# Dependency records per block instead of per tensor in a fused attention and feed-forward layer

## What was changed

Each large tensor gets a list of `Buf` records in place of one: lnxT, lnx2T and the V tensors one for each 128 tokens, Q, K and rT one for each pair of heads, and each P tensor one for each block of 128 keys. Every operation names only the records of the blocks it touches. Memory, instructions, their order within each engine and the arithmetic are the same; only semaphore waits differ.

```diff
-            Pa, BPa = self.sb(g3, f"P{si}a", [128, TT * 512], BF16)
+            Pa, _ = self.sb(g3, f"P{si}a", [128, TT * 512], BF16)
...
+            Psets.append((Pa, [self.k.buf(f"P{si}a{t}") for t in range(TT)],
+                          Pb, [self.k.buf(f"P{si}b{t}") for t in range(TT)]))
...
+                xdeps = [BxTl[tc * 4 + i] for i in range(4)]
...
-                        reads=[BWqk, BxT], writes=[self.Bps[psj]], inc=(dc == 7))
+                        reads=[BWqk] + xdeps, writes=[self.Bps[psj]], inc=(dc == 7))
...
-                        reads=[self.Bps[psj]], writes=[BdstT])
+                        reads=[self.Bps[psj]], writes=[Bdl[hp]])
...
-                            reads=[Bpb, BVA], writes=[self.Bps[psj]],
+                            reads=[Bpl[sc], BVAl[sc]], writes=[self.Bps[psj]],
...
-                            reads=[BKT, Brhs_q], writes=[self.Bps[psj]], inc=not bd)
+                            reads=[BKTl[hp], qd], writes=[self.Bps[psj]],
+                            inc=not bd)
...
-                            reads=[self.Bps[psj]], writes=[Bpb])
+                            reads=[self.Bps[psj]], writes=[Bpl[sc]])
...
-                                reads=[Bpb], writes=[Bpb])
+                                reads=[Bpl[sc]], writes=[Bpl[sc]])
...
-                                reads=[self.Bp["tri"], self.Bp["zero"], Bpb],
-                                writes=[Bpb])
+                                reads=[self.Bp["tri"], self.Bp["zero"], Bpl[sc]],
+                                writes=[Bpl[sc]])
```

More of the change, by code:

```diff
@@ L405, in build @@
         g1 = ExitStack()
-        lnxT, BlnxT = self.sb(g1, "lnxT", [128, 8 * T], BF16)
+        lnxT, _ = self.sb(g1, "lnxT", [128, 8 * T], BF16)
+        BlnxTl = [self.k.buf(f"lnxT{t}") for t in range(TT)]
         wst = [self.sb(g1, f"wst{j}", [128, D], BF16) for j in range(2)]
@@ L410, in build @@
         g2 = ExitStack()
-        QT, BQT = self.sb(g2, "QT", [128, 8 * T], BF16, side="right")
-        KT, BKT = self.sb(g2, "KT", [128, 8 * T], BF16, side="right")
+        QT, _ = self.sb(g2, "QT", [128, 8 * T], BF16, side="right")
+        KT, _ = self.sb(g2, "KT", [128, 8 * T], BF16, side="right")
+        BQTl = [self.k.buf(f"QT{h}") for h in range(8)]
+        BKTl = [self.k.buf(f"KT{h}") for h in range(8)]
         g1b = ExitStack()
@@ L421, in build @@
             self.ln_tile(xt[:, :], Bxt, xt[:, :], Bxt, out_bf=lb[:, :], Bout_bf=Blb)
-            self.transpose_tile(lb[:, :], Blb, lnxT, BlnxT, tt, 2 + tt % 2)
-        self.qkv(Wqk, BWqk, 2048, None, None, 0, 0, lnxT, BlnxT,
-                 QT, BQT, KT, BKT, None, None)
+            self.transpose_tile(lb[:, :], Blb, lnxT, BlnxTl[tt], tt, 2 + tt % 2)
+        self.qkv(Wqk, BWqk, 2048, lnxT, BlnxTl, QT, BQTl, KT, BKTl)
         k.bury(BWqk)
@@ L427, in build @@
         g2b = ExitStack()
-        VA, BVA = self.sb(g2b, "VA", [128, TT * 1040], BF16, side="right")
+        VA, _ = self.sb(g2b, "VA", [128, TT * 1040], BF16, side="right")
+        BVAl = [self.k.buf(f"VA{t}") for t in range(TT)]
         g1c = ExitStack()
@@ L431, in build @@
         self.load_wT("pool", self.i["aWqkv"], 8, wst, Wv, BWv, 1024, psj=-1, row0=16)
-        self.qkv_v(Wv, BWv, 1024, 0, lnxT, BlnxT, VA, BVA)
-        k.bury(BWv, BlnxT, *[b for _, b in wst], *[b for _, b in xin],
+        self.qkv_v(Wv, BWv, 1024, 0, lnxT, BlnxTl, VA, BVAl)
+        k.bury(BWv, *BlnxTl, *[b for _, b in wst], *[b for _, b in xin],
                *[b for _, b in lnb])
@@ L440, in build @@
         for si in range(2):
-            Pa, BPa = self.sb(g3, f"P{si}a", [128, TT * 512], BF16)
-            Pb, BPb = self.sb(g3, f"P{si}b", [128, TT * 512], BF16)
-            Psets.append((Pa, BPa, Pb, BPb))
+            Pa, _ = self.sb(g3, f"P{si}a", [128, TT * 512], BF16)
+            Pb, _ = self.sb(g3, f"P{si}b", [128, TT * 512], BF16)
+            Psets.append((Pa, [self.k.buf(f"P{si}a{t}") for t in range(TT)],
+                          Pb, [self.k.buf(f"P{si}b{t}") for t in range(TT)]))
         ONc = [self.sb(g3, "ONc0", [128, 4 * 1024], BF16)]
[L445 to L448, removed]
+        self.attention(QT, BQTl, KT, BKTl, VA, BVAl, Psets, ONc, bd=False,
+                       QuStg=None)
+        for (Pa, BPal, Pb, BPbl) in Psets:
+            k.bury(*BPal, *BPbl)
+        k.bury(*BQTl, *BKTl, *BVAl, *[b for _, b in ONc])
         g3.close()
@@ L453, in build @@
         g4 = ExitStack()
-        lnx2T, Blnx2T = self.sb(g4, "lnx2T", [128, 8 * T], BF16, side="right")
+        lnx2T, _ = self.sb(g4, "lnx2T", [128, 8 * T], BF16, side="right")
+        Blnx2Tl = [self.k.buf(f"lnx2T{t}") for t in range(TT)]
         g4b = ExitStack()
@@ L477, in build @@
                  reads=[Bx2], writes=[Blb])
-            self.transpose_tile(lb[:, :], Blb, lnx2T, Blnx2T, tt, 2 + tt % 2)
+            self.transpose_tile(lb[:, :], Blb, lnx2T, Blnx2Tl[tt], tt, 2 + tt % 2)
         k.bury(BWoT, *[b for _, b in wst2], *[b for _, b in xin2],
@@ L484, in build @@
         g6 = ExitStack()
-        QT2, BQT2 = self.sb(g6, "QT2", [128, 8 * T], BF16)
-        KT2, BKT2 = self.sb(g6, "KT2", [128, 8 * T], BF16)
+        QT2, _ = self.sb(g6, "QT2", [128, 8 * T], BF16)
+        KT2, _ = self.sb(g6, "KT2", [128, 8 * T], BF16)
+        BQT2l = [self.k.buf(f"QT2{h}") for h in range(8)]
+        BKT2l = [self.k.buf(f"KT2{h}") for h in range(8)]
         g6b = ExitStack()
-        VA2, BVA2 = self.sb(g6b, "VA2", [128, TT * 1040], BF16)
+        VA2, _ = self.sb(g6b, "VA2", [128, TT * 1040], BF16)
+        BVA2l = [self.k.buf(f"VA2{t}") for t in range(TT)]
         g5 = ExitStack()
@@ L495, in build @@
                        writes=[Bfq])
[L496 to L499, removed]
+        self.qkv(fq, Bfq, 3 * D, lnx2T, Blnx2Tl, QT2, BQT2l, KT2, BKT2l)
+        self.qkv_v(fq, Bfq, 3 * D, 2048, lnx2T, Blnx2Tl, VA2, BVA2l)
+        k.bury(Bfq, *Blnx2Tl)
         g5.close()
@@ L503, in build @@
         g8 = ExitStack()
-        rT, BrT = self.sb(g8, "rT", [128, 8 * T], BF16, side="right")
+        rT, _ = self.sb(g8, "rT", [128, 8 * T], BF16, side="right")
+        BrTl = [self.k.buf(f"rT{h}") for h in range(8)]
         g7 = ExitStack()
@@ L528, in build @@
                         self.ps[psj][:, :], AF.Copy),
-                        reads=[self.Bps[psj]], writes=[BrT])
+                        reads=[self.Bps[psj]], writes=[BrTl[hp]])
                 else:
@@ L547, in build @@
                     self.sb_p["uv"][:, 8 + hp: 9 + hp], None, ALU.add, ALU.bypass),
-                    reads=[BQT2, self.Bp["uv"]], writes=[Bq])
+                    reads=[BQT2l[hp], self.Bp["uv"]], writes=[Bq])
                 jc_min = max(0, (T - 128 * (tt + 1)) // 512)
@@ L560, in build @@
                             start=True, stop=True, tile_position=(r0, 0)),
-                            reads=[Bq, BrT], writes=[self.Bps[psj]])
+                            reads=[Bq, BrTl[hp]], writes=[self.Bps[psj]])
                         if jc % 2 == 0:
@@ L578, in build @@
                           writes_acc=[self.Bs["bd"][head]])
-        k.bury(*[b for _, b in qv], *[b for _, b in bst], BrT)
+        k.bury(*[b for _, b in qv], *[b for _, b in bst], *BrTl)
         stg8.close()
@@ L585, in build @@
         for si in range(2):
-            Pa, BPa = self.sb(g9, f"fP{si}a", [128, TT * 512], BF16, side="right")
-            Pb, BPb = self.sb(g9, f"fP{si}b", [128, TT * 512], BF16, side="right")
-            Psets2.append((Pa, BPa, Pb, BPb))
+            Pa, _ = self.sb(g9, f"fP{si}a", [128, TT * 512], BF16, side="right")
+            Pb, _ = self.sb(g9, f"fP{si}b", [128, TT * 512], BF16, side="right")
+            Psets2.append((Pa, [self.k.buf(f"fP{si}a{t}") for t in range(TT)],
+                           Pb, [self.k.buf(f"fP{si}b{t}") for t in range(TT)]))
         ONc2 = [self.sb(g9, "fONc0", [128, 4 * 1024], BF16, side="right")]
@@ L594, in build @@
                  for j in range(2)]
-        self.attention(QT2, BQT2, KT2, BKT2, VA2, BVA2, Psets2, ONc2,
+        self.attention(QT2, BQT2l, KT2, BKT2l, VA2, BVA2l, Psets2, ONc2,
                        bd=True, QuStg=QuStg)
-        for (Pa, BPa, Pb, BPb) in Psets2:
-            k.bury(BPa, BPb)
-        k.bury(BQT2, BKT2, BVA2, *[b for _, b in ONc2],
+        for (Pa, BPal, Pb, BPbl) in Psets2:
+            k.bury(*BPal, *BPbl)
+        k.bury(*BQT2l, *BKT2l, *BVA2l, *[b for _, b in ONc2],
                *[b for _, b in QuStg])
@@ L657, in build, with qkv @@
         return self.nc
-    def qkv(self, Wqk, BWqk, wrow_qk, Wv, BWv, wrow_v, v_off,
-            xT, BxT, QTo, BQTo, KTo, BKTo, VAo, BVAo):
+    def qkv(self, Wqk, BWqk, wrow_qk, xT, BxTl, QTo, BQTl, KTo, BKTl):
         k, T, TT, TC = self.k, self.T, self.TT, self.TC
         for ec in range(16):
-            dstT, BdstT = (QTo, BQTo) if ec < 8 else (KTo, BKTo)
+            dstT, Bdl = (QTo, BQTl) if ec < 8 else (KTo, BKTl)
             hp = ec % 8
@@ L682, in qkv, with qkv_v @@
```

(27 more changed lines are left out.)

## The program it belongs to

```python
# per core: x [2048, 1024], 16 heads of 64
xn = layernorm(x)
q, k, v = heads(xn @ Wqkv.T)
s = clip(q @ k.T / 8, -10, 10) + causal_mask
x = x + (softmax(s) @ v) @ Wout.T                 # first attention
y = layernorm(x)
q, k, v = heads(y @ fWqkv); r = heads(pe @ Wr)
s = ((q + u) @ k.T + rel_shift((q + v_bias) @ r.T)) / 8, causal
h = ln(y + (softmax(s) @ v) @ Wo)                 # second attention
h = ln(h + relu(h @ Wff1) @ Wff2)
h = ln(h + top1_gate * expert(h))                 # 8 experts, all computed, masked
out = x + h @ fWout
```

## Where the time went without the edit

| | |
|---|---|
| time before, median of 2 runs | 8863.08 us (8662.75 and 9063.41) |
| the profiled execution: its time | 8604.09 us |
| the profiled execution: its span, slowest core | 8603.0 us |
| busy: TensorE, ScalarE, VectorE | 74%, 24%, 21% of the span |
| granted TensorE clock, 390 to 560, 560 to 760, 760 to 970 us | 0.53, 0.55, 0.61 of full |
| granted TensorE clock, 3600 to 8603 us | 0.92 of full |
| ScalarE's waits for VectorE on the P tensors, first attention | 43.4 us in all |
| the same, second attention | 5.4 us in all, not counting rows under 0.6 us |
| first attention's diagonal mask copies on VectorE (L806) | 256 of 295 ns |
| TensorE's wait for lnxT's last write before the first projection | 0.9 us |

### Profiler output for the unedited kernel

How to read it: one execution, slowest core, us unless ns; L and a number is a source line. 1 busy time by engine, 2 the same in 40 slices (tenths; PEclk the granted TensorE clock), 3 DMA queues, 4 the chain that set the end, 5 groups by cost and what they waited for, 6 DMA issues and landing times.

```text
span 8603.0 us, 118024 instructions; the slowest of 8 cores (8519.3 to 8603.0 us)
## 1 busy us (share of the span) xinstructions
PE 6335.0 (74%) x39984; PEld 3537.7 (41%) x39984; DVE 1790.9 (21%) x4261; ACT 2027.0 (24%) x4069; POOL 344.6 (4%) x654
## 2 busy tenths in 40 slices
PE   2867547544589933476599898989989898999923
PEld 1323213100244411244366565656656565655611
DVE  3365431244421113222200000000000000000034
ACT  0146300122234410022122222222222222222200
POOL 0000000000000000000100101010000101010000
PEclk9855668655555666788799999999999999999955
DMA  4000121333344552411600405050220505040021
GB/s 102 8 11 6 49 99 35 83 142 137 102 87 92 106 101 66 94 35 42 109 12 17 80 8 89 8 89 8 46 51 11 86 11 86 11 81 16 6 67 66
DMA packets 598599, 506.57 MB, mean 59 GB/s; under 512 B 376712, under 2 KB 458888, under 8 KB 598032
## 3 DMA queue, kind: packets, MB, share of 16 engines
q1 hardware_dynamic: 503648, 322.79, 13.4%
q0 software_dynamic: 94384, 176.24, 13.1%
HBM read 524.10 MB, written 150.99 MB: 78 GB/s over the span
## 4 chain that ended last, share of the span: by engine, by line
PE 60%; DMA 18%; DVE 11%; issue 6%; ACT 3%; SPq 1%; DVEq 1%; POOL 0%; ACTq 0%; POOLq 0%
PE ps L1058 21%; PE ps L1044 21%; DMA W<-fWe 8%; PE ps L774 4%; PE ps L784 3%; PE ps L668 3%; PE ps L302 2%; DVE bst L568 2%; DMA bd<-bst 2%; PE ps L720 2%; PE ps L557 1%; PE ps L691 1%; DMA W<-fWff 1%; PE ps L1023 1%; SPq L128 1%
## 5 line engine op out<-in xcount | busy, mean ns | idle before, releaser
L1058 PE MATMUL ps<-W,hidT 128*128 128x512 bf16 x9216 | 2031.5, 383 | 216.4 <-DMA W<-fWe 158.5
L1044 PE MATMUL ps<-mhw,W 128*128 128x256 bf16 x16384 | 1863.4, 272 | 35.3 <-DMA mhw<-h2T 28.4
L1050 ACT ACTIVATE hidT<-ps,c_be1c 128x256 bf16<-128x256 f32 x2048 | 971.6, 474 | 2909.5 <-PE ps L1044 2907.6
L1044 PEld LDWEIGHTS ps<-mhw,W 128*128 128x128 bf16 x16384 | 1470.1, 97 | 431.7 <-issue 58.2
L1058 PEld LDWEIGHTS ps<-W,hidT 128*128 128x128 bf16 x9216 | 901.3, 98 | 1331.2 <-issue 279.6
L948 DVE SCALAR_TENSOR_TENSOR msel<-ps,c_maskg,msel 128x512 bf16<-128x512 f32 x256 | 192.2, 751 | 3685.7 <-PE ps L1058 3685.7
L557 PE MATMUL ps<-rT,qv 64*128 64x512 bf16 x640 | 270.1, 596 | 334.2 <-DVE qv L545 226.9
L128 POOL DMA_DIRECT2D W<-fWe x512 | 270.9, 534 | 3873.6 <-PE ps L1044 3358.3
L774 PE MATMUL ps<-qu,KT 64*128 64x512 bf16 (+3 forms) x640 | 330.3, 516 | 45.3 <-DVE qu L746 45.3
L784 PE MATMUL ps<-c_ident,bdsh 128*128 128x128 bf16 x2176 | 334.0, 296 | 17.1 <-DMA bdsh<-bd 17.0
L568 DVE CAST bst<-ps 128x512 bf16<-128x512 f32 x384 | 260.4, 690 | 323.2 <-PE ps L557 163.7
(11 more groups left out here) (167 smaller groups left out, 3998.2 us busy)
## 6 DMA issues: line engine op xcount, KB each, us to landing
W<-fWe POOLq DMA_DIRECT2D x512, 256.0 KB, 12.8
bdsh<-bd SPq DMA_DIRECT2D x448, 128.0 KB, 3.0
bd<-bst SPq DMA_DIRECT2D x64, 512.0 KB, 2.6
mhw<-h2T SPq DMA_DIRECT2D x64, 512.0 KB, 4.2
bd<-bst SPq DMA_DIRECT2D x64, 384.0 KB, 2.3
bd<-bst SPq DMA_DIRECT2D x64, 256.0 KB, 2.1
W<-fWff POOLq DMA_DIRECT2D x64, 256.0 KB, 13.6
bd<-zfill SPq DMA_DIRECT2D x32, 256.0 KB, 4.8
```

The costliest lines, as they stand in the source:

```text
L1044: k.op("pe", lambda e, fc=fc, dc=dc, psj=psj: e.matmul(self.ps[psj][:, 0:256], W1[:, dc * FF + fc * 128: dc * FF + fc * 128 + 128], hT[:, ...
L1050: k.op("act", lambda e, fc=fc, psj=psj: e.activation(hid[:, fc * 256: fc * 256 + 256], self.ps[psj][:, 0:256], AF.Relu, bias=b1sb[:, boff ...
L1058: k.op("pe", lambda e, fc=fc, t2=t2, dh=dh, psj=psj: e.matmul(self.ps[psj][:, :], hid[:, fc * 256 + t2 * 128: fc * 256 + t2 * 128 + 128], ...
```

## On the chip

New time over old: 0.9953, so close to no change.

The changed kernel takes 8646.88 us (median of 34 runs), the kernel before 8722.99 us (median of 33). Both medians hold runs in which one die (cores 0 to 3 or 4 to 7) ran at a lower clock; over the undisturbed runs alone the ratio is 0.9953, 95% interval 0.9929 to 0.9976. That is 0.47%, or about 40 us of 8603, where the prediction had some 10.

What follows compares the result with a forecast made beforehand. Removable waits of about 50 us of 8603 (0.6%) were the gain's ceiling, with 5 to 15 us plus 1 or 2 elsewhere saved, some 10. From 8604 profiled and 8663 timed it expected 8640 us, range 8570 to 8800.

Steps and rivals of the forecast that it cites:

- the place: First attention: ScalarE's exponential of block sc+1 waits for VectorE's clamp or mask copy of block sc, 43.4 us; second attention regains nothing.
- the waits which show: ScalarE's idle waits, 43.4 us in the first attention, about 50 us in all, taken as the ceiling, 0.6%.
- how much of the diagonal is absorbed: First attention's diagonal blocks: VectorE is the fuller engine, its queue remains, so only 5 to 15 of 43 us are saved.
- The rival: Behind 3600 us: denser work lowers the granted clock 4%, adding some 170 us, to about 8820; given little, slower by over 2% 0.03.
- the 10 us forecast as the gain: Whole kernel: 5 to 15 us saved in the first attention and 1 or 2 elsewhere, some 10 us, 0.1%.

## Looking back

### Why the prediction was right in the place and wrong in the size

**The main cause.** The gain of 0.47% (about 40 us) is 38.4 us in the first attention, 558.6 to 520.2 us, and comes from the records of the P tensors: with these alone changed, the stage took 519.6 us. ScalarE's exponential of a key block no longer waits for VectorE's clamp or mask copy of the block before. To part the two, the wait was put back into the changed kernel, once for the blocks off the diagonal (with the first one on it), once for the other three on it. The stage took 545.0 us with the first and 538.0 us with the second:

| wait | saved when taken away while the other stays | lost when put back alone |
|---|---|---|
| off the diagonal | 558.6 - 538.0 = 20.6 us | 545.0 - 520.2 = 24.8 us |
| on the diagonal | 558.6 - 545.0 = 13.6 us | 538.0 - 520.2 = 17.8 us |

So the larger part, 21 to 25 us, is from blocks off the diagonal, where the old trace showed 0.8 us of waiting for VectorE in three rows.

**Right: the place.** The prediction named the exponentials of the first attention as the ones that wait, and held that nothing comes back in the second attention and next to nothing from the other records. The runs agree as far as they can be read: with the P records alone the first attention has its whole gain, and the second attention took 817.9 us before and 823.0 us after by the median of its cores, with a scatter of 36 to 38 us between cores.

**Wrong: that the waits which show are all there are.** The step that failed took the waits of the idle view, 43.4 us and 50 with the others, as the ceiling of what the change can give back, and placed them on the diagonal. Idle time is counted between the end of one row and the start of the next. Exponentials of 512 columns last 0.60 us by their rows, but two that may follow each other start 0.48 to 0.50 us apart, so their rows overlap by 0.1 us. Delayed by 0.07 us, the next one still starts before or just as the row ahead ends: the engine looks full, and is late. 384 exponentials (24 blocks and 2 heads for each of 8 pairs) went from 0.547 to 0.479 us apart, 26 us of ScalarE's time, of which 20.6 us were saved at the end of the stage. With the wait off the diagonal put back alone, in a kernel whose wait view shows 4.8 us, they were 0.559 us apart, 31 us, of which 24.8 us reached the end. A wait for a clamp two blocks back, which had ended, cost 2.4 us: it is the clamp not yet ended that costs, not the waiting instruction. The sign was there to be read before the change: in the old timeline the first two exponentials of a pair, which wait for no clamp, start at 583.12 and 583.62 us, 0.50 apart, and the next two into the same tensor at 584.21 and 585.30, 1.09 for two. On the diagonal the idle view was short as well: it shows some 43 us, and ScalarE's time there fell by 73 us.

The Trainium skill, "Perfetto Trace Analysis", section "DVE / Act Engine Instruction (TENSOR_ADD, Activation, etc)", says why such rows overlap: a row ends when the memory has acknowledged all writes, while the next instruction may begin to fetch its data once execution has ended. The trace agrees (0.60 us rows, 0.48 us apart).

**Nearly right: how much of the diagonal is absorbed.** The prediction held that of the 43 us that show, 5 to 15 are saved since VectorE's queue sets the pace there. Measured are 14 to 18. Most of it was absorbed as said: ScalarE's time on the diagonal fell from 4.67 to 2.39 us for a pair, 73 us over the 32 pairs, and a fifth to a quarter of that reached the end of the stage. What did reach it is VectorE's own gain: its eight mask copies of a pair took 4.29 us from first to last start before and 3.85 us after, 14 us over the 32 pairs, and 4.28 us again with the wait put back on the diagonal. The prediction read its rows as standing without a gap. There too a small wait, for ScalarE's exponential, was hidden in the overlap of rows.

**The rival.** A lower clock in the feed-forward part, which would have made the kernel slower, did not come as an effect of the change: from 3600 to 8500 us the granted clock was 0.93 on each of cores 0 to 3 in the profiles of both kernels. Cores 4 and 5 of the changed kernel had 0.91. Lower clocks than that came in some executions of both kernels, whose times reach 9284.05 us before and 9212.43 us after.

**The time itself.** 8640 us was forecast and 8646.88 measured, but the kernel before, measured with it, had 8722.99 us, well above the 8663 that the forecast started from. The closeness is luck and says nothing on the 10 us forecast as the gain; the ratio of 0.9953 and the stage do.

### What to carry to other kernels

The wait view counts only gaps between rows. Before taking it as a ceiling, compare how far apart starts of one engine's equal instructions are where nothing binds them with how far apart they are under the dependency: the difference times the count is what that engine loses, shown or not (26 us here, of which 21 reached the end of the stage). For a buffer written block by block by one engine and finished in place by another, record each block by itself; where such a record is put back for a test, see that nothing else is recorded with it.

### What was not expected of the hardware

- Exponentials of 512 columns started 0.48 us apart while their rows grew from 0.60 to 0.69 us within one pair (557.26 to 560.60): the duration in a row of a queued instruction isn't its cost, the spacing is. The median row of those into P0a grew from 597 to 653 ns in a stage that became 7% shorter.
- A semaphore wait for something that has ended is nearly free when the engine is busy (2.4 us for 336), but behind a wait that is still open a further, already satisfied one seems to cost. When the wait off the diagonal was put back in a form that also made each exponential wait for an old operation of ScalarE itself, the exponential started 0.144 us after the clamp's end in the mean, and the stage took 553.0 us; without that second wait these were 0.106 us and 545.0 us. On the diagonal the same two forms gave 542.1 and 538.0 us. By the code the forms differ in nothing else; that the second wait costs the same elsewhere was not tried.
- The two parts of the wait add up to 42.6 us put back one by one and to 34.2 us taken away first, around the 38.4 us of both: each is worth more where the other is gone, and why was not tested.
